# An attention and feed-forward layer: x loaded already transposed from batch 10 on, and q's high part stored once and stacked by six transfers

## What was changed

From batch 10 on, x is also loaded in transposed form: the host hands over a second, transposed copy of x (xt), and load_xt brings one batch of it into xT. The row factors rs1 of the batch are stored in memory (rs_scratch) and loaded again as one row sent to all 128 partitions (rsb); GpSimd multiplies xT with rsb into xnT. The transposes of xn on TensorE and the copy on ScalarE are not executed for these 22 batches. x itself is still loaded for the statistics and the residual sum, two batches earlier than before (batch w = s + 5). Up to step 7 the engines keep the old order (step_rows, with the first step written out); from step 8 on they follow a new one (step), in which, among other things, the scores of the batch open TensorE's step. q's high part is stored once, and stack_q reads it twice: six transfers in place of two, each writing every third row of qst. The sum of attention and x is written into X in place, so yb and GpSimd's copy keep_y are gone. The increments of a passing semaphore (stand_alone) are gone in these steps too.

```diff
--- before.py
+++ after.py
+FIRST_XT = 10
+
+COLUMNS = FIRST_XT - 2
...
-    qt_d = nc.dram_tensor("qt_scratch", (2, (H + 2) * HD, PARTS, S), FP16, kind="Internal").ap()
+    qt_d = nc.dram_tensor("qt_scratch", (2, (H + 2) * HD, 2, S), FP16, kind="Internal").ap()
+    rs_d = nc.dram_tensor("rs_scratch", (2, S), FP32, kind="Internal").ap()
     ctx = ExitStack()
...
+            def load_xt(b):
+                sp.dma_start(xT[:, b.k % 3, :, :], xt_d[:, b.k, :, :]).then_inc(xt_in[b.k % 3], DMA)
+
+            def store_scales(b):
+                sp.wait_ge(rs_ready, b.at(1, 1))
+                if b.k >= FIRST_XT + 2:
+                    sp.wait_ge(rs_in[b.par], scales_of(b) - DMA)
+                sp.dma_start(rs_d[b.par].rearrange("(p t) -> p t", p=P), rs1[:, b.k % 4, :]).then_inc(rs_stored[b.par], DMA)
+
+            def load_scales(b):
+                sp.wait_ge(rs_stored[b.par], scales_of(b))
+                if b.k >= FIRST_XT + 2:
+                    sp.wait_ge(xnT_ready, (b - 2).at(1, 1))
+                sp.dma_start(rsb[:, b.par, :], rs_d[b.par:b.par + 1, :].to_broadcast([P, S])).then_inc(rs_in[b.par], DMA)
+
...
             def stack_q(b):
 
-                src = qt_d[b.par].rearrange("r n q -> (r n) q").rearrange("(i r) q -> r i q", r=3 * HR)
-                sp.dma_start(qst[0:2 * HR, b.par, 0:NSL:2, :], src[0:2 * HR]).then_inc(qst_in[b.par], DMA)
-                sp.dma_start(qst[0:2 * HR, b.par, 1:NSL:2, :], src[HR:3 * HR, 0:5]).then_inc(qst_in[b.par], DMA)
+
+                for n, part in enumerate((0, 1, 0)):
+                    src = qt_d[b.par, :, part, :].rearrange("(i r) q -> r i q", r=3 * HD)
+                    sp.dma_start(qst[n:2 * HR:PARTS, b.par, 0:NSL:2, :], src[0:2 * HD]).then_inc(qst_in[b.par], DMA)
+                    sp.dma_start(qst[n:2 * HR:PARTS, b.par, 1:NSL:2, :], src[HD:3 * HD, 0:5]).then_inc(qst_in[b.par], DMA)
 
...
+            def step(w, l, a, m, c, d, f, g):
+                if m.exists:
+                    sp.wait_ge(s_done, (c - 1).at(6, 6))
+                    if (m - 2).exists:
+                        sp.wait_ge(kst_in[m.par], (m - 2).at2(4 * DMA))
+                        sp.wait_ge(m_in[m.par], (m - 2).at2(DMA))
+                    load_kst(m)
+                    sp.wait_ge(qt_stored[m.par], m.at2(2 * DMA))
+                    stack_q(m)
+                if l.exists:
+                    load_scales(l)
+                if (w - 1).exists:
+                    store_scales(w - 1)
                 if a.exists:
                     sp.wait_ge(qh_ready, a.at(1, 1))
-                    stand_alone(sp)
                     store_q(a, qh, 0)
-                    store_q(a, qh, 2)
                     sp.wait_ge(ql_ready, a.at(1, 1))
-                    stand_alone(sp)
                     store_q(a, ql, 1)
                 if m.exists:
                     store_maxima(m)
-
-            schedule(sp, step, 0, NB)
+                if c.k == COLUMNS:
+                    sp.wait_ge(kt_stored, NKC * PARTS * DMA)
+                nx = w + 1
+                if nx.exists:
+                    sp.wait_ge(x_in[nx.par], (nx - 2).at2(DMA))
+                    load_x(nx)
+                if a.exists:
+                    sp.wait_ge(v_done, (a - 2).at(1, 1))
+                    sp.dma_start(zc[:, a.par, :], zz_d[:, a.k, :]).then_inc(zc_in[a.par], DMA)
+                if g.exists:
+                    store_output(g)
+                if (w - 1).exists:
+                    sp.wait_ge(xnT_ready, a.at(1, 1))
+                    load_xt(w - 1)
+
+            schedule(sp, step_rows, 1, COLUMNS)
+            schedule(sp, step, COLUMNS, NB)
...
             def scale_x(b):
 
+                pool.wait_ge(rs_ready, b.at(1, 1))
+                if (b - 1).exists:
+                    pool.wait_ge(xT_done, (b - 1).at(1, 1))
+                nc.gpsimd.tensor_tensor(xn[:, :, :], X[:, bass.ds(b.index() * 2, 2), :],
+                                        rs1[:, b.k % 4, :].unsqueeze(2).to_broadcast([P, 2, D]), ALU.mult).then_inc(xn_ready, 1)
+
+            def row_scales(b):
+
                 pool.wait_ge(stats1, b.at(2, 2))
                 if (b - 1).exists:
-                    pool.wait_ge(xn_ready, (b - 1).at(1, 1))
-                stand_alone(pool)
-                nc.gpsimd.tensor_scalar(ve1[:, :], mv1[:, :, 1], EPS, 1.0, ALU.add, ALU.mult).then_inc(scale1, 1)
-                pool.wait_ge(scale1, b.at(2, 1))
-                nc.gpsimd.tensor_tensor(rs1[:, :], ve1[:, :], mhalf[:, :], ALU.pow).then_inc(scale1, 1)
-                pool.wait_ge(scale1, b.at(2, 2))
-                stand_alone(pool)
-                if (b - 1).exists:
-                    pool.wait_ge(xT_done, (b - 1).at(1, 1))
-                    stand_alone(pool)
-                nc.gpsimd.tensor_tensor(xn[:, :, :], X[:, bass.ds(b.index() * 2, 2), :],
-                                        rs1[:, :].unsqueeze(2).to_broadcast([P, 2, D]), ALU.mult).then_inc(xn_ready, 1)
+                    pool.wait_ge(rs_ready, (b - 1).at(1, 1))
+                nc.gpsimd.tensor_scalar(ve1[:, :], mv1[:, b.par, :, 1], EPS, 1.0, ALU.add, ALU.mult).then_inc(scale1, 1)
+                pool.wait_ge(scale1, b.at(1, 1))
+                if (b - 4).exists:
+
+                    if b.k - 4 < FIRST_XT:
+                        pool.wait_ge(xn_ready, (b - 4).at(1, 1))
+                    else:
+                        pool.wait_ge(rs_stored[b.par], scales_of(b - 4))
+                nc.gpsimd.tensor_tensor(rs1[:, b.k % 4, :], ve1[:, :], mhalf[:, :], ALU.pow).then_inc(rs_ready, 1)
+
+            def scale_transposed(b):
+                pool.wait_ge(xt_in[b.k % 3], ((b.k - FIRST_XT) // 3 + 1) * DMA)
+                pool.wait_ge(rs_in[b.par], scales_of(b))
+                pool.wait_ge(q_done, (b - 1).at(1, 1))
+                halves = lambda t: t.rearrange("p k (t q) -> p k t q", t=2)
+                nc.gpsimd.tensor_tensor(halves(xnT[:, :, :]), halves(xT[:, b.k % 3, :, :]),
+                                        rsb[:, b.par, :].rearrange("p (q t) -> p t q", t=2).unsqueeze(1).to_broadcast([P, 2, 2, P]),
+                                        ALU.mult).then_inc(xnT_ready, 1)
+
+            def scale(b):
+                if b.k < FIRST_XT:
+                    scale_x(b)
+                else:
+                    scale_transposed(b)
...
-            def keep_y(f):
-                pool.wait_ge(y_ready, f.at(1, 1))
-                stand_alone(pool)
-                nc.gpsimd.tensor_copy(X[:, bass.ds(f.index() * 2, 2), :], yb[:, f.k % 4, :, :]).then_inc(y_kept, 1)
 
...
+            def step(w, l, a, m, c, d, f, g):
                 if f.exists:
-                    keep_y(f)
+                    scale_y(f)
+                if l.exists:
+                    scale(l)
+                if w.exists:
+                    row_scales(w)
                 if m.exists:
                     split_v(m)
-                if isinstance(c.i, int) and c.k < LATE:
-                    split_keys(c.k + 1)
-
-            schedule(pool, step, 0, NB)
+                if l.exists:
+                    diagonal_keys(l)
+
+            schedule(pool, step_rows, 1, COLUMNS)
+            schedule(pool, step, COLUMNS, NB)
...
             def residual(d, bank):
                 dve.wait_ge(attn_done, d.at(1, 1))
-                if (d - 4).exists:
-                    dve.wait_ge(y_kept, (d - 4).at(1, 1))
-                    stand_alone(dve)
-                nc.vector.tensor_tensor(yb[:, d.k % 4, :, :], bank[:, 0:2 * D].rearrange("p (j c) -> p j c", j=2),
+                nc.vector.tensor_tensor(X[:, bass.ds(d.index() * 2, 2), :], bank[:, 0:2 * D].rearrange("p (j c) -> p j c", j=2),
                                         X[:, bass.ds(d.index() * 2, 2), :], ALU.add).then_inc(y_ready, 1)
...
+            def step(w, l, a, m, c, d, f, g):
+                if d.exists:
+                    reciprocals(d)
+                    outputs(d)
+                if m.exists:
+                    maximum(m, 2)
+                if c.exists:
+                    low_part(c, 0)
+                    low_part(c, 1)
+                if a.exists:
+                    q_low(a)
+                if m.exists:
+                    maximum(m, 3)
+                if c.exists:
+                    low_part(c, 2)
+                if g.exists:
+                    output_sums(g)
+                if w.exists:
+                    x_statistics(w)
+                if a.exists:
+                    maximum(a, 0)
+                if c.exists:
+                    low_part(c, 3)
+                    low_part(c, 4)
+                if a.exists:
+                    maximum(a, 1)
+                if w.exists:
+                    x_moments(w)
+                if d.exists:
+                    residual(d, M0)
+                if c.exists:
+                    low_part(c, 5)
+                if d.exists:
+                    y_statistics(d)
+                    y_moments(d)
+
```

(228 more changed lines are left out.)

162 lines of the change are left out of this document (70 added, 92 removed).

## What the kernel has to compute

```python
Q = (layernorm(x) @ Wq.T).reshape(B, xN, 16, 16)
KV = (z @ Wkv.T).reshape(B, zN, 2, 16, 16)
K, V = KV[:, :, 0], KV[:, :, 1]
attn = softmax(einsum('bqhd,bkhd->bhqk', Q, K) * 16 ** -0.5)
x = x + einsum('bhqk,bkhd->bqhd', attn, V).reshape(B, xN, 256) @ Wo.T
xf = layernorm(x)
shared = square(relu(xf @ Ws1)) @ Ws2
prob = trunc(one-hot of the best two of (xf @ Wr), weighted by their softmax)
x = x + shared + sum_e(square(relu(xf @ W1[e])) @ W2[e] * prob[e])
```

## Where the time went without the edit

| | before |
|---|---|
| median of 3 runs | 417.0 us (416.85 to 417.08) |
| the profiled execution's own time | 416.78 us |
| its span | 415.0 us |
| TensorE busy in matmuls (PE), share of the span | 397.9 us, 96% |
| TensorE weight loads (PEld) | 344.5 us, 83% |
| VectorE (DVE) | 376.1 us, 91% |
| ScalarE (ACT) | 333.2 us, 80% |
| GpSimd (POOL) | 273.9 us, 66% |
| SyncE's DMA queue q1, share of 16 engines | 61.08 MB, 59.5% |
| chain that ended last: PE, DVE | 87%, 6% |

### One profiled run, no edit

One profiled execution on the slowest core, in us unless ns is written; L12 is line 12 of the kernel. 1 busy time (PEld: TensorE's weight loads), 2 busy tenths in 40 slices (PEclk: granted clock), 3 DMA queues, 4 the chain that ended last, 5 costly groups with the idle time before them and its releaser, 6 DMA issues.

```text
span 415.0 us, 12941 instructions
## 1 busy us (share of the span) xinstructions
PE 397.9 (96%) x4330; PEld 344.5 (83%) x4330; DVE 376.1 (91%) x889; ACT 333.2 (80%) x691; POOL 273.9 (66%) x429
## 2 busy tenths in 40 slices
PE   8898899999999999999999999999999999998993
PEld 4566799888988898888988999888988999886772
DVE  6968989999999999999999999999999999987677
ACT  2468888888888888888888888888888888888841
POOL 5684788888886666776666666776666666733311
PEclk9999999999999999999999999999999999999999
DMA  8676678887676656666766466666666556554001
GB/s 273 191 163 158 164 165 213 213 213 191 164 185 160 145 129 159 166 167 150 173 147 144 102 162 165 168 168 164 159 145 144 143 134 152 143 142 99 28 28 51
DMA packets 131938, 63.59 MB, mean 153 GB/s; under 512 B 39808, under 2 KB 131296, under 8 KB 131872
## 3 DMA queue, kind: packets, MB, share of 16 engines
q1 hardware_dynamic: 130576, 61.08, 59.5%
q10 hardware_dynamic: 1296, 1.68, 1.2%
HBM read 35.04 MB, written 24.81 MB: 144 GB/s over the span
## 4 chain that ended last, share of the span: by engine, by line
PE 87%; DVE 6%; issue 2%; ACT 2%; POOL 2%; DMA 1%; DVEq 0%; POOLq 0%; ACTq 0%
PE M L1143 20%; PE M L1155 13%; PE psO L1102 12%; PE M L1134 10%; PE psS L1083 9%; PE psA L1114 8%; PE M L1191 6%; PE M L1185 2%; PE psA L1127 2%; PE psA L1128 2%; PE psA L1121 2%; DVE nm L871 1%; DMA X<-in_x 1%; DVE st L879 1%; ACT ph L582 1%
## 5 line engine op out<-in xcount | busy, mean ns | idle before, releaser
L862 DVE TENSOR_TENSOR pl<-psS,ph 128x512 f16<-128x512 f32 x192 | 120.9, 643 | 19.2 <-ACT psS L584 17.7
L582 ACT ACTIVATE ph<-psS,sscale 128x512 f16<-128x512 f32 x192 | 123.8, 645 | 2.4 <-PE psS L1083 2.3
L584 ACT ACTIVATE psS<-psS,sscale 128x512 f32<-128x512 f32 x192 | 118.5, 617 | 0.0
L871 DVE TENSOR_REDUCE nm<-psA 128x8 f32<-128x616 f32 x126 | 97.8, 776 | 4.6 <-PE psA L1114 3.7
L499 POOL TENSOR_TENSOR kbd<-kth,headmask 128x616 f16<-128x616 f16 x64 | 76.6, 1218 | 2.7 <-ACT kth L569 2.5
L1102 PE MATMUL psO<-vh,ph 128*128 128x34 f16 (+1 forms) x704 | 73.2, 178 | 1.7 <-DVE pl L862 1.6
L1102 PE MATMUL psO<-vh,pl 128*128 128x34 f16 (+1 forms) x704 | 72.7, 177 | 0.0
L1102 PE MATMUL psO<-vl,ph 128*128 128x34 f16 (+1 forms) x704 | 72.6, 177 | 0.0
L481 POOL TENSOR_TENSOR vm<-vf,vmask 128x336 f32<-128x336 f32 x32 | 24.3, 759 | 70.9 <-ACT vf L606 70.5
L1102 PEld LDWEIGHTS psO<-vh,ph 128*128 128x128 f16 x704 | 61.0, 96 | 5.8 <-DVE pl L862 2.6
L1083 PE MATMUL psS<-qst,kst 128*128 128x256 f16 x352 | 63.9, 271 | 0.0
(11 more groups left out here) (139 smaller groups left out, 806.5 us busy)
## 6 DMA issues: line engine op xcount, KB each, us to landing
qst<-qt_scratch SPq DMA_DIRECT2D x32, 288.0 KB, 3.5
X<-in_x SPq DMA_DIRECT2D x32, 256.0 KB, 4.5
qt_scratch<-qh SPq DMA_DIRECT2D x64, 128.0 KB, 2.4
out<-ost SPq DMA_DIRECT2D x32, 256.0 KB, 3.1
qst<-qt_scratch SPq DMA_DIRECT2D x32, 240.0 KB, 4.4
qt_scratch<-ql SPq DMA_DIRECT2D x32, 128.0 KB, 2.6
zc<-in_zz SPq DMA_DIRECT2D x32, 90.0 KB, 4.2
qst<-mh SPq DMA_DIRECT2D x32, 88.0 KB, 2.7
```

What stands on the lines that cost most here:

```text
L582: nc.scalar.activation(ph[:, e, 0:n, :], src, ACT.Exp, scale=sscale[:, 0:1])
L584: nc.scalar.activation(src, src, ACT.Exp, scale=sscale[:, 0:1]).then_inc(ph_ready, 1)
L862: nc.vector.tensor_tensor(pl[:, e, 0:n, :], psS[e][:, 0:n * S].rearrange("p (n q) -> p n q", n=n), ph[:, e, 0:n, :], ALU.subtract).then_in ...
L871: nc.vector.tensor_reduce(nm[:, t, 8 * h:8 * h + 8].rearrange("p (g h) -> p g h", g=2), src, AX.X, ALU.max, negate=True).then_inc(max_read ...
```

## Expected

TensorE was taken to bound the stretch, VectorE close behind. Removed transposes give 0.46 us a batch, 10.1 us over 22 batches; a quarter goes, about 7.5 us remain, so 409.5 us, range 404 to 417 us.

## Measured

The kernel now needs 8.3% more time.

The changed kernel took 451.69 us (median of 4 runs, 450.4 to 455.57) against 417.04 us of the kernel before on the same chip: a ratio of 1.0825 with a 95% interval of 1.0765 to 1.0885. It is 34.7 us slower.

What follows compares the result with a forecast made beforehand.

Steps and rivals of the forecast that it cites:

- TensorE losing four transposes in each of 22 batches: On TensorE from batch 10 on: their slot of 0.46 us a batch goes, 10.1 us over the 22 batches.
- six more transfers: In SyncE's queue, each batch: about six more issues at up to 0.52 us, some 3 us of an 11.8 us step, should fit.
- TensorE bounded the kernel: Where the change acts: matmuls cover 100.00 of 100 us from 150 to 250 us, VectorE follows with 94.74 us.
- three quarters of 0.46 us forecast: TensorE's step: the transposes' slot is 0.46 us a batch, and a quarter of the gain was expected to go.
- 7.5: Over the 22 batches from 10 on: about 7.5 us of the 10.1 us gain remain, VectorE leaving almost no slack.
- the estimate of 0.72: DMA engines: share about 0.72 instead of 0.60, estimated from some 256 KB more a batch.
- The forecast's rival: New steps: late stacking holds scores, or VectorE's order delays it, 0.8 us over 24 steps, about 426 us; slower had 0.19.

## Afterwards

### Why the prediction was wrong

The prediction was 409.5 us, from TensorE losing four transposes in each of 22 batches. The kernel took 451.7 us.

**Main cause.** SyncE's time for issuing transfers became the limit of the step, the stretch in which the pipeline moves on by one batch. Nineteen issues a batch took it 12.0 us from one end of the list to the other, where a step had lasted 11.7 us. With the stacking of before put back alone (two transfers for six, one store more) the kernel took 416.7 us, where the kernel before took 418.2 us on the same chip: this one part of the change carries all of the 34.7 us. Six more transfers of 64 bytes each, added to that kernel, raised the ratio to the kernel before from 0.9965 to 1.039, about 18 us, so issues cost time even when they carry next to nothing. The DMA engines were not the limit: with two transfers they were busier (0.84 against 0.69 of 150 to 350 us) and the kernel was faster.

**The step that failed** was that six more transfers, "some 3 us more of an 11.8 us step", "should fit". Their number was right, 19 for 13; the term was too small. The issues of a step sum to 11.3 us in the mean (fifteen steps from 148 us on) against 6.3 us before (seventeen steps from 140 us on): 5.0 us more, not 3. Each of the six transfers that write every third row takes 0.60 us to issue, though it carries a third of the bytes, where the two before took 0.38 and 0.51 us. What it grows into was not asked either. SyncE's waits in the kernel before, from 150 to 350 us (total, times, longest):

```profile
SPq L273 <- PE psS L1083: 24.8, 18, 1.9
SPq L273 <- ACT qh L594: 22.0, 17, 1.3
SPq L273 <- DVE ost L924: 19.2, 16, 1.6
SPq L273 <- DVE ql L932: 6.2, 15, 0.6
```

They are 72 us in 17 steps, 4.2 us in each, for the scores, the output sums and the two parts of q. That was the room. The kernel with the stacking of before put back, and the kernel before with nothing changed but the stacking by six transfers, both sum to 8.7 us of issues in these later steps and lost nothing there, or 0.2 us; 11.3 us, with the short gaps between the issues 12.3 us, did not fit.

**Where it acted.** Half of the loss, 17.8 us, came up to batch 10, the first that takes x transposed; the six transfers in the kernel before, alone, lost 14.1 us there. In those steps SyncE also stores keys and waits for them at the start of the next step, so a longer list delays the store, and its landing of 4.6 us comes on top: 13.3 us in the one step followed (53.10 to 66.36 us). In steps of this kind 10.8 us had gone by batch 8; 6.9 us more went in the two steps in which the old order of the engines gives way to the new. From batch 10 on the six transfers alone lost 0.2 us and the transposed x with two transfers won 5.8 us, but both together lost 17.3 us: each fits SyncE's list, both overflow it.

**Number and pattern.** With six transfers of neighbouring rows, 0.44 us each, and q's high part stored twice as before the change, the kernel took 433.2 us in its one run. So of the 35 us about 16.5 go with the number of transfers and about 18.5 with writing every third row. That the pattern costs by issuing, not in the DMA engines, is read from the gapless list of SyncE and from the landing, a median of 2.6 us with every third row and 2.8 us with neighbouring rows; no run separated the two. Nor was the late landing of the maxima (5.9 us in the chain, 2.7 us in the median before) separated from the late issue.

**TensorE's clock** fell too. Its mean share of full speed was 0.972 over the 450.6 us, so about 25 us ran at 1.2 instead of 2.4 GHz. That is at most some 12.5 us of lost work, an estimate from these two numbers. No run separated it, but the loss does not need it: with two transfers and the six tiny ones the granted clock was 1.00 from 150 to 350 us, and matmuls still covered only 190.4 of those 200 us.

**What was right.** TensorE bounded the kernel, and the transposes were worth what was forecast: with the two transfers put back, matmuls cover 199.2 of the 200 us and steps came every 11.3 us, 0.36 us less than before, against three quarters of 0.46 us forecast. That kernel won only 5.8 us from batch 10 on, not 7.5, and lost nearly all of it, 5.4 us, up to batch 10, most of that in the two steps of the change of order; what lost it there wasn't tried. The DMA share of the kernel after, 0.69, was near the estimate of 0.72, but in a kernel that had slowed down. The forecast's rival, scores held by late stacking in the new steps, 426 us in all, named the waiting scores, though they waited for the maxima issued behind the stacking; it had only the 24 new steps, and was too small.

The Trainium skill, "Perfetto Trace Analysis", section "What 'DMA-bound' means", lists among the limits an issuing engine whose track is solid with DMA slices; by that rule, the trace agrees, with its 12.0 us of issues without a gap above 0.12 us. The same section has large descriptors as what matters then. No run here changed the row size of the stacking: with rows of the same 512 bytes, six transfers in place of two cost 16.5 us, so here it is fewer transfers that help. The Trainium skill, "DMA: Bandwidth & Descriptors", section "Issuing engines are not separate DMA queues", has issuing from several engines save only the time to initiate, usually small beside the transfer; 0.60 us is small beside 2.6 us to landing, but nineteen issues, one behind the other, made up the step.

### What to carry to other kernels

Add up what one queue issues in a step, by the durations of its own rows, before adding transfers to it, and compare the sum with the step that the bound engine could reach after the change. Then follow the last transfers of the list: what must land before the next step opens moves back by all that is put ahead of it. Moving issues to another engine helps little where they stand in that engine's own path: with three moved to ScalarE, between a copy and its next exponentials, the kernel still lost 29.6 us to the kernel before, against 34.7 us.

### What the runs showed of the hardware

The time to issue hardly followed the bytes: a median of 0.25 us for 64 bytes; for 288 KB on 96 neighbouring rows 0.37 us in the kernel before and 0.45 us in the changed kernel with two transfers; 0.44 us for 96 KB on 32 neighbouring rows; 0.60 us for 96 KB on every third row. About once a step of the kernel after one issue took 1.2 to 2.4 us instead, with no wait named (1.75 us at 304.26 us); in the kernel before, such issues of 1.0 to 2.0 us come in about every second step. Their cause is open. The granted clock, the share of full speed that TensorE is given, was 0.93 and 0.97 in two stretches in which TensorE idled 6.9 and 2.3 of 50 us (100 to 150 and 150 to 200 us of the kernel after), and 1.00 in the next, in which it idled 4.0 us. The query matmuls took 406 ns in the mean of the whole run against 380 ns before.
